# Transposed input layouts, a folded query norm and a reordered attention loop in an attention and ternary-FFN kernel

**Profiler page.** How to read it: one execution, slowest core, us unless ns; L and a number is a source line. 1 busy time by engine, 2 the same in 40 slices (tenths; PEclk the granted TensorE clock), 3 DMA queues, 4 the chain that set the end, 5 groups by cost and what they waited for, 6 DMA issues and landing times.

```text
span 231.7 us, 3892 instructions
## 1 busy us (share of the span) xinstructions
PE 179.5 (77%) x1208; PEld 121.2 (52%) x1208; DVE 170.3 (74%) x349; ACT 155.2 (67%) x218; POOL 134.0 (58%) x227
## 2 busy tenths in 40 slices
PE   3997665998984985995868669975966999997483
PEld 3955544575853753764645436542533566563362
DVE  3358194469799299688685953679989999999932
ACT  2254658668686258587573694896968999898520
POOL 7114151715957428656374064458897899999700
PEclk9999779799999799999999656995599999999855
DMA  5999000000000000000000000000001010110011
GB/s 144 335 386 312 3 0 0 1 3 1 1 0 3 0 0 3 0 1 3 0 0 0 3 0 0 0 1 4 0 1 45 25 45 23 45 40 28 25 47 45
DMA packets 8849, 9.13 MB, mean 39 GB/s; under 512 B 1536, under 2 KB 8448, under 8 KB 8832
## 3 DMA queue, kind: packets, MB, share of 16 engines
q1 hardware_dynamic: 8544, 8.65, 11.3%
q10 hardware_dynamic: 288, 0.26, 0.4%
HBM read 6.82 MB, written 2.10 MB: 38 GB/s over the span
## 4 chain that ended last, share of the span: by engine, by line
DVE 37%; PE 33%; ACT 14%; issue 10%; POOL 2%; DMA 2%; DVEq 1%; ACTq 0%; POOLq 0%
PE bank L605 6%; DVE hh L1254 5%; PE bank L486 5%; DVE c_max L1274 5%; PE bank L520 4%; DVE u_max L1127 3%; DVE max_part L997 3%; PE wide L539 3%; PE bank L764 3%; ACT probsT L822 3%; ACT w_tanh L850 3%; ACT q_x L882 2%; DVE m_x L1134 2%; POOL u L413 2%; PE wide L745 2%
## 5 line engine op out<-in xcount | busy, mean ns | idle before, releaser
L432 POOL TENSOR_TENSOR c_h<-hh,g3b 128x1024 f32<-128x1024 f32 x15 | 35.5, 2368 | 7.6 <-DVE hh L1254 5.7
L745 PE MATMUL wide<-wT,xqT 128*128 128x512 bf16 x128 | 33.9, 409 | 4.7 <-DVE hh L1254 4.1
L764 PE MATMUL bank<-wT,hT 128*128 128x256 bf16 x128 | 20.1, 310 | 8.9 <-DVE hT L1266 8.6
L605 PE MATMUL bank<-woutT,attnT 128*128 128x256 f32 x64 | 18.9, 447 | 9.2 <-DVE attnT L1025 9.2
L413 POOL TENSOR_TENSOR u<-xc,g 128x512 f32<-128x512 f32 x16 | 20.0, 1274 | 7.3 <-ACT q_x L882 7.3
L939 ACT ACTIVATE q_h<-c_h,round_c,qs_h 128x1024 f32<-128x1024 f32 x16 | 19.8, 1239 | 6.1 <-DVE qs_h L1287 6.1
L486 PE MATMUL bank<-ident,probs 128*128 128x128 f32 x128 | 17.4, 280 | 7.1 <-ACT probsT L822 6.2
L745 PEld LDWEIGHTS wide<-wT,xqT 128*128 128x128 bf16 (+1 forms) x128 | 12.5, 103 | 19.2 <-issue 5.6
L764 PEld LDWEIGHTS bank<-wT,hT 128*128 128x128 f16 x128 | 12.9, 109 | 17.8 <-DVE hT L1266 12.7
L822 ACT COPY probsT<-bank 128x512 f32<-128x512 f32 x32 | 17.3, 591 | 6.4 <-PE bank L486 6.3
L997 DVE TENSOR_REDUCE max_part<-wide 128x16 f32<-128x1024 f32 x16 | 18.7, 1211 | 3.9 <-PE wide L539 3.9
(11 more groups left out here) (157 smaller groups left out, 410.9 us busy)
## 6 DMA issues: line engine op xcount, KB each, us to landing
w_in<-in_L_ffn_w SPq DMA_DIRECT2D x3, 1024.0 KB, 9.6
out<-y SPq DMA_DIRECT2D x16, 128.0 KB, 1.7
x_sb<-in_x SPq DMA_DIRECT2D x1, 1280.0 KB, 12.9
x_sb<-in_x SPq DMA_DIRECT2D x1, 512.0 KB, 4.4
g3b<-in_L_ffn_g SPq DMA_DIRECT2D x1, 512.0 KB, 8.0
x_sb<-in_x SPq DMA_DIRECT2D x1, 256.0 KB, 3.0
wq_in<-in_L_xattn_Wq ACTq DMA_DIRECT2D x2, 128.0 KB, 3.9
wout_in<-in_L_xattn_Wout SPq DMA_DIRECT2D x1, 256.0 KB, 12.5
```

The source lines that it names most:

```text
L432: g.tensor_tensor(out=c_h[:, t, :], in0=hh[:, t, :], in1=g3b[:], op=ALU.mult).then_inc(c_ready, 1)
L605: last = nc.tensor.matmul(bank4[:, t * D:(t + 1) * D], attnT[:, c, t * P:(t + 1) * P], woutT[:, c, :], start=(c == 0), stop=(c == DC - 1))
L745: last = nc.tensor.matmul(wide[:, (w * 2 + n) * 512:(w * 2 + n + 1) * 512], xqT_cols(T, w * DC + c), w_cols[:, 4 * n:4 * n + 4, c, :], sta ...
L764: nc.tensor.matmul(down_banks[t][:, 0:D], hT[:, t, n, :], w_cols[:, n, :, :], start=(n == 0), stop=False)
```

**Starting point.**

| | before |
|---|---|
| time, median of 3 runs | 235.02 us (234.96 to 287.61) |
| profiled execution's own time | 233.39 us |
| its span | 231.7 us |
| busy share PE / DVE / ACT / POOL | 77% / 74% / 67% / 58% |
| chain that ended last | DVE 37%, PE 33%, ACT 14%, issue 10% |
| stretch 92 to 109 us (attention) | PE 13.47, DVE 13.69, ACT 12.15, POOL 10.21 us busy of 17 |
| stretch 126 to 143 us (last iteration) | DVE 11.26 us busy of 17, PEclk 0.61 |
| stretch 143 to 226 us (FFN) | PE 66.84, DVE 71.58, ACT 67.23, POOL 63.47 us busy of 83 |
| FFN products `hh` late in the chain, start | 203.48, 207.19, 210.92, 214.61 us |
| HBM read / written | 6.82 / 2.10 MB |

**Reference program.**

```python
def attn(q, latent_kv, Wq, Wkv_expand, Wout):       # q = layernorm(x)
    k, v = jnp.split(latent_kv @ Wkv_expand.T, 2, axis=-1)
    scores = jnp.einsum('bhqd,bhkd->bhqk', heads(q @ Wq.T), heads(k)) / sqrt(16)
    p = softmax(jnp.where(causal, scores, finfo.min))
    return merge(jnp.einsum('bhqk,bhkd->bhqd', p, heads(v))) @ Wout.T

def linear_bit(x, w, g):
    x = g * (x * rsqrt(mean(x * x) + 1e-8))
    scale = 127.0 / clip(max(abs(x)), 1e-4)
    xq = clip(round(x * scale), -128, 127) / scale
    s = mean(abs(w))
    return xq @ (round(tanh(w / (s + 1e-8))) * arctanh(s)).T

x = x + attn(layernorm(x), ctx_512, Wq, Wkv_expand, Wout)
n = layernorm(x)
x = x + linear_bit(silu(linear_bit(n, w1, g1)) * linear_bit(n, w2, g2), w3, g3)
```

**Modification.** The host also passes x, the context and all weights transposed, so that the kernel holds x twice (2 MB more). All transpositions of weights, context and norm on TensorE go. The mean is taken out of the query weight (a matmul against a constant matrix and one VectorE instruction), and the reciprocal deviation becomes the scale of the exponential. Ternary weights are rounded straight into their place. Centring and gain become one VectorE instruction; the token scales go to GpSimd. `k_diag` and `v_pair` get two buffers, token transpositions go through bank 7, reciprocals through bank 4. All loops are unrolled, and the attention lists are reordered; ternary weights are made in iterations 2 to 5. The FFN's work for one tile is the same.

```diff
 # start (TensorE)
-                square_T(bank7, wq_in).then_inc(wqT_done, 1)
-                normT(0)
-                    last = transpose(bank4[0:L, n * P:(n + 1) * P], ctx_in[:, n, :])
-                    last = transpose(wide[0:L, n * P:(n + 1) * P], wkv_in[:, n, :])
+                for kc in range(DC):
+                    last = nc.tensor.matmul(wide[:, 0:D], mean_w[:], wq_in[:, kc, :], start=(kc == 0),
+                                            stop=(kc == DC - 1))
...
 # VectorE
-                    for t in range(TB):
-                        last = v.tensor_scalar(xc[:, t, :], x_sb[:, tile_cols(b, t)], fb_mv[:, t, 0:1], None,
-                                               ALU.subtract)
+                    for t in range(TB):
+                        last = v.scalar_tensor_tensor(
+                            out=u[:, t, :, :], in0=x_tile(b, t).unsqueeze(1).to_broadcast([P, 2, D]),
+                            scalar=fb_mv[:, b, t, 0:1], in1=g12[:], op0=ALU.subtract, op1=ALU.mult)
...
-                    v.tensor_scalar(w_tern[:], w_tanh[:], ROUND, ROUND, ALU.add, ALU.subtract).then_inc(tern_ready, 1)
+                    v.tensor_scalar(wT[:, i * WN:(i + 1) * WN], w_tanh[:], ROUND, ROUND, ALU.add,
+                                    ALU.subtract).then_inc(tern_ready, 1)
...
 # VectorE, one iteration: after (the one before is printed above)
+                    if j >= 2:
+                        token_recip(j - 2)
+                    if j >= 1:
+                        residual(j - 1)
+                    maximum(j + 1, 0)
+                    maximum(j + 1, 1)
+                    split_maxima(j + 1)
+                    if j >= 1:
+                        measure_sum(j - 1)
+                    maxima_T_copy(j + 1)
+                    if live(j + 2):
+                        measure(j + 2)
+                    if j >= 1:
+                        aggregate_sum(j - 1)
+                        centre_gain(j - 1)
+                    if live(j + 2):
+                        aggregate(j + 2)
+                    divide(j)
+                    if j >= 1:
+                        token_max(j - 1)
+                    if 3 <= j < 6:
+                        ternary(j - 3)
+                    if j == 1:
+                        weight_means()
+                    if j == 2:
+                        series()
+                        log_input()
+                    if j == 6:
+                        log_branch()
+                    sums(j + 1)
...
 # ScalarE, one iteration
-                    a.activation(probs[:, t, :], wide[:, t * 1024:(t + 1) * 1024], ACT.Exp).then_inc(probs_ready, 1)
+                        a.activation(probs[:, t, :], wide[:, t * 1024:(t + 1) * 1024], ACT.Exp,
+                                     scale=ln_rstd[:, b, t:t + 1]).then_inc(probs_ready, 1)
...
+                    if j > 0:
+                        recip_widen(j)
+                    if j >= 2:
+                        quantise(j - 2)
+                    if j > 0:
+                        recip_T_copy(j)
+                    probs_T_copy(j, 0)
+                    probs_T_copy(j, 1)
+                    exponentials(j + 1)
+                    if live(j + 2):
+                        query_copy(j + 2)
+                    if j == 0:
+                        abs_sums(1)
+                        abs_sums(2)
+                    if j >= 2:
+                        tokens_T_copy(j - 2)
+                    if 2 <= j < 5:
+                        weight_tanh(j - 2)
...
 # TensorE, one iteration
+                    scores(j + 1)
+                    if j > 0:
+                        recip_T(j)
+                    probs_T(j, 0)
+                    probs_T(j, 1)
+                    maxima_T(j + 1)
+                    if live(j + 2):
+                        query(j + 2, 0)
+                    subtract_maxima(j + 1)
+                    weigh(j)
+                    if live(j + 2):
+                        query(j + 2, 1)
+                    if j >= 2:
+                        tokens_T(j - 2)
+                    project(j)
...
 # GpSimd
-                        last = g.tensor_tensor(out=u[:, t, :, :],
-                                               in0=xc[:, t, :].unsqueeze(1).to_broadcast([P, 2, D]),
-                                               in1=g12[:], op=ALU.mult)
+                def token_scales(b):
+                    need(pool, u_max_ready, b + 1)
+                    g.tensor_tensor(out=um_x[:, b, :, :], in0=u_max[:, b, :, :],
+                                    in1=fb_a[:, b, :].unsqueeze(2).to_broadcast([P, TB, 2]),
+                                    op=ALU.mult).then_inc(um_scaled, 1)
+                    need(pool, um_scaled, b + 1)
+                    g.tensor_scalar(m_x[:, b, :, :], um_x[:, b, :, :], CLIP, None, ALU.max).then_inc(mx_ready, 1)
```

More of the change, by code:

```diff
@@ L161, in build_program @@
[L161 to L178, removed]
@@ L219, in build_program @@
         y = sb("y", [P, 2, D])
[L221 to L224, removed]
+        wide = bank("wide", 2048)
+        bank4, bank5, bank6, bank7 = bank("bank4"), bank("bank5"), bank("bank6"), bank("bank7")
@@ new lines, in build_program, with group @@
+        halves = (bank6, bank7)
+        down_banks, hT_banks = (bank4, bank7), (bank5, bank6)
+        GROUPS = ((0, 1), (1, 2), (2, 4), (4, 8))
+        x_in = [sem(f"x_in{i}") for i in range(len(GROUPS))]
+        xT_in = [sem(f"xT_in{i}") for i in range(len(GROUPS))]
+        def group(b):
+            return next(i for i, (first, end) in enumerate(GROUPS) if first <= b < end)
+        wq_ld, ctx_ld, wkv_ld, wout_ld, g12_ld, g3_ld = map(sem, (
+            "wq_ld", "ctx_ld", "wkv_ld", "wout_ld", "g12_ld", "g3_ld"))
@@ L243, in top_half, with live, x_tile @@
             return ap.bitcast(bf16).rearrange("p (n two) -> p n two", two=2)[:, :, 1]
[L245 to L251, removed]
-                for t in range(TB):
-                    slot(TB * j + t, t, j)
-            for T in range(NT - 2 * TB, NT + 3):
-                slot(T, T % TB, T // TB)
+        def live(b):
+            return 0 <= b < B
         def live_tile(T):
-            return not isinstance(T, int) or 0 <= T < NT
+            return 0 <= T < NT
         def last_tile(T):
-            return isinstance(T, int) and T == NT - 1
-        def tile_cols(b, t, n=D):
-            return bass.ds(b * BD + t * D, n)
+            return T == NT - 1
+        def x_tile(b, t):
+            return x_sb[:, b * BD + t * D:b * BD + (t + 1) * D]
         with nc.Block() as block:
@@ L299, in _, with load_x, load_xT @@
-                with sp.Fori(0, B) as j:
-                    for t in range(TB):
-                        store(TB * j + t, t)
+                def load_x(i):
+                    first, end = GROUPS[i]
+                    sp.dma_start(x_sb[:, first * BD:end * BD].rearrange("p (n d) -> p n d", d=D),
+                                 x_d[first:end].rearrange("b (t p) d -> p (b t) d", p=P)).then_inc(x_in[i], 16)
+                def load_xT(i):
+                    first, end = GROUPS[i]
+                    sp.dma_start(xT[:, :, first * S:end * S],
+                                 xT_d[:, first * S:end * S].rearrange("(c p) n -> p c n", p=P)).then_inc(xT_in[i], 16)
@@ L302, in _ @@
+                load_x(3)
+                sp.dma_start(g3b[:], g3_d.partition_broadcast(P)).then_inc(g3_ld, 16)
+                for T in range(NT):
+                    sp.wait_ge(y_ready, T + 1)
+                    sp.dma_start(out_d.rearrange("b s d -> (b s) d")[T * P:(T + 1) * P, :],
+                                 y[:, T % TB, :]).then_inc(stored[T % TB], 16)
                 for t in range(TB):
@@ new lines, in _ @@
+                pool.wait_ge(sel_in_set, 1)
+                pool.wait_ge(kT0_set, 1)
+                keys(0)
+                norm(0)
+                pool.wait_ge(small_set, 2)
+                pool.wait_ge(kT1_set, 1)
+                keys(1)
+                pool.wait_ge(v_early, 1)
+                values(0)
+                values(1)
+                g.memset(round_c[:, 0:1], ROUND + INT_BIAS)
+                g.memset(round_c[:, 1:2], -float(INT_BIAS))
+                g.memset(round_c[:, 2:3], ROUND + HALF_BIAS)
@@ L426, in iteration @@
-                    values(j + 1)
-                    half_sums(j + 1)
+                        norm(j + 2)
+                    if j >= 1:
+                        factor(j - 1)
+                    if j >= 1 and live(j + 1):
+                        if j == 1:
+                            pool.wait_ge(v_early, 2)
+                        if j == 3:
+                            pool.wait_ge(v_late, 2)
+                        values(j + 1)
+                    if live(j + 1):
+                        half_sums(j + 1)
@@ L429, in gained @@
+                    if j >= 1:
+                        token_scales(j - 1)
+                for j in range(B - 1):
+                    iteration(j)
```

(82 more changed lines are left out.)

1074 lines of the change are left out of this document (445 added, 629 removed).

**Outcome.** Faster: a run takes 6.6% less time than it did.

The changed kernel took 221.07 us, the median of four runs (218.15 to 221.68), against 234.99 us: a ratio of 0.9345, 95% interval 0.9217 to 0.9474. That is 14 us less, where 28 us were forecast.

A forecast was written before the change was run, and what follows sets the result against it. The prediction took the kernel before the FFN as bound by its attention loop, VectorE and TensorE taking turns, and the late FFN tiles as having VectorE full. It summed 235 - 9 - 15 - 4 = 207 us, range 197 to 218.

The forecast's parts named there:

- the start: Before scores of batch 1: transpositions and ScalarE's norm leave the path, scores at about 22 us instead of 31, 9 less.
- the attention loop: Seven iterations, averaging 15.8 us before, were to fall by 2.2 us each, about 15 us less.
- the entry to the FFN: Up to tile 7's product: one token maximum and the scales leave VectorE, 4 us less.
- the iteration of 13.6 us: Attention loop: average iteration expected with engine hops, tanh, rounding and the logarithm's series, against 15.8 us before.
- VectorE's remaining work of 10.6 us: Attention loop: VectorE's work left per batch after losing centring, clip and small scale operations, about 10.6 us.
- an estimate of 1.3: Attention loop: centring with gain was to cost VectorE some 1.3 us a batch, from 0.65 us for a 512-wide product.
- less VectorE work there means an earlier tile 7: Entry to the FFN: with one token maximum and the scales off VectorE, 4 us less up to tile 7's product.
- The late tiles: FFN's late tiles, 3.7 us apart with VectorE full, were to keep their pace: 0 us.
- The end: Stretch after tiles 7 to 15: no gain forecast, 0 us.
- The way to end slower: Loop: reciprocals, maxima and weighing share bank 4, iterations 1.5 us longer, slow clock some 3 us; about 240 us, chance 0.02.

The follow-up runs named there:

- the kernel with everything that helped: Changed kernel with both list reorders, tile 1 and logarithm with product scales earlier, two centred-input buffers, nine start warm-up matmuls, epsilon as tensor add: 192.14 us.

**Why the prediction was wrong.**

The forecast was 207 us with a range of 197 to 218; measured were 221.07 us, against 234.99 before. The direction was right, the size was half. It added up three terms: 9 us from the start, 15 from the attention loop and 4 from the entry to the FFN.

**The main cause.** The change took some 16 us of work from VectorE and 12 us each from ScalarE and GpSimd (busy times of the two traces), and laid out the four engines' lists so that they wait for one another in a ring. Loop iterations with token quantisation last 14.3 to 17.2 us, where those of the kernel before without weight work last 13.7 to 14.7 us. In the ring, GpSimd's half sums stand behind two power chains (deviation and factor) on fresh statistics, the row sums behind them, ScalarE's quantisation ahead of the copy of the transposed reciprocals, and TensorE's transposition of the reciprocals ahead of that of the probabilities, which had been ready for 7 us. With GpSimd's list alone reordered the kernel took 210.91 us, with TensorE's and ScalarE's alone 210.42, with both 203.12, and its iterations 12.0 to 12.5 us, with VectorE busy 11.3 of 12.0. No operation was added or taken away for that.

**The loop, forecast 15 us less, measured 6.4.** The step that failed is the iteration of 13.6 us, which was VectorE's remaining work of 10.6 us plus an allowance for hops between engines; measured were 14.9 us on average. VectorE's work was sized well: it is 10.5 us a batch in the changed kernel (73.75 us in seven iterations), and centring with gain cost 1.42 us against an estimate of 1.3. But VectorE did not bound the changed loop; it waited 3.4 us at a time for the half sums. The lists of all four engines lay open in the diff, and I read them for the work that they hold, not for the path from one iteration to the next. Once the ring was opened the iteration was 12.0 us, better than I had put it, and the loop 84.8 us, where the forecast had some 95.

**The slow clock is mostly a follower, and the smaller part.** TensorE was granted 0.80 of its clock in iterations 2 to 4. With filler matmuls in its wait it had 1.00 in iterations 2 to 6, and these still took 14.3 to 15.4 us; the loop took 101.0 us instead of 104.2 and the kernel 218.83 us. So of the loop's shortfall of 8.6 us against the forecast the clock is some 3 us. Where the waits were removed, the clock came back by itself. A turn of the ring was 16.6 us long in the changed kernel and 15.4 with the fillers. The clock is 0.9 us of that difference (eight transpositions of 1.94 us against 1.06); the half sums, which ran beside VectorE's rounding of the weights and took 3.5 us instead of 2.5, would be 1.0 more, but with the fillers the rounding held up GpSimd's power by 0.7 us instead.

**The start, forecast 9 us less, measured 5.9.** The transpositions left the path as forecast. What the sum left out is that they had kept TensorE busy (granted clock 1.00 from 7 to 15 us before). In their place it waited 2.05 us for the context, and the key and query matmuls then took 3.65 and 3.63 us in a stretch granted 0.57 of the clock. With nine warm-up matmuls in that wait they took 1.98 and 1.99 us, the scores of batch 1 started at 22.7 us (forecast 22) and the kernel took 216.27 us. The Trainium skill, TensorE: Matmul & The Clock Gate, What's actually happening, says that "the default state is throttled, and activity releases the throttle"; the rows agree.

**The entry to the FFN, forecast 4 us less, measured 2.9 more.** The step that failed is that less VectorE work there means an earlier tile 7. The first gate needs the product scales. These come from a logarithm whose tail the change moved from the start of the last iteration to its end, and GpSimd makes them for six batches at once, behind its half sums. A table load (1.28 us), the gate and a copy followed; TensorE waited 3.43 us for all this, and its next matmuls went at half clock. With both reorders the entry took 47.6 us; with the logarithm's tail and the scales of five batches moved forward as well, 40.7 us, and the kernel took 198.6 us against 203.12. What each of the two moves gives alone is open. Starting tile 1 early, which looked like the greater fault because VectorE waited 7 us there, gave 2.2 us of the entry in the trace and nothing that the medians show (202.9 us against 203.12).

**The late tiles, forecast unchanged, measured 3.86 us apart instead of 3.72.** I took the FFN's work for one tile to be the same. One GpSimd operation on a single column has another form (a tensor-scalar instead of a tensor add), and GpSimd is as full there as VectorE, 29.5 and 29.1 of 30.9 us. With the old form put back alone the tiles were 3.73 us apart, and in the kernel with everything that helped 3.69; in the nine kernels with other changes and the new form they were 3.81 to 3.86.

**The end, forecast unchanged, measured 3.7 us shorter.** The last matmuls were at a clock of 0.61 in the trace before and 0.99 in that after. The change isn't needed to explain this: in kernels with the same end as the changed one the clock was anywhere between 0.61 and 0.99, and the end lasted 13.5 to 17.0 us. The 3.7 us are luck of the two traces that are compared; between them, the stretches that the forecast names and the tiles gained only 8.2 us.

**The way to end slower** that I named, reciprocals, maxima and weighing in one bank making iterations longer by 1.5 us, foresaw the effect but not its cause. Three iterations (2 to 4) did get longer than those without weight work before, by 2 to 3 us, but by the order of the lists; with bank 4 shared as it is and the order mended, an iteration is 12.0 us.

**What to carry to other kernels.**

When a change reorders software-pipelined lists on several engines, don't forecast from one engine's work until you have followed one buffer around the loop: for each engine, which instruction stands just ahead of the one that the others wait for, and is its input from this iteration or the last. Put what consumes fresh results (here the power chains and the quantisation) behind what others wait for (the half sums, the copies), and the one-time scalar work that gates the next stage as early as its input allows. Where TensorE's small work is taken out of a start, check what it did for the clock of the work that stays.

**What was not expected of the hardware.**

- In the FFN's tiles, adding a constant to one column on GpSimd cost 0.33 us from its start to that of the next operation as a tensor-scalar, and 0.16 us as a tensor add with a constant column; before the first there was also a gap of 0.08 us.
- VectorE's rounding of 2048 elements a partition took 1.16 to 1.22 us away from GpSimd's half sums and 1.42 to 2.16 us beside them, and the pair of half sums took up to 3.48 us instead of 2.48. Which of the two pays depends on which comes first: with the rounding moved, GpSimd's clip of four elements took 1.16 us instead of 0.23.
- In nine traced executions with this start unchanged TensorE waited 0.81 to 2.44 us for the context. In seven the wait was 1.70 us or more, and the mean clock from 7 to 15 us 0.57 to 0.63. In one it was 1.29 us, and the mean clock 0.79. In the ninth it was 0.81 us, and the clock stayed at 1.00. One and the same start therefore has the scores of batch 1 between 21.2 and 25.2 us.
